# Reordering the opening of a gated cross-attention and mixture-of-experts layer

### What is the reference?

```python
x = x + tanh(g_xattn) * xattn(layernorm(x), ctx, Wq, Wk, Wv, Wout, bout)
x = x + tanh(g_ffn)  * moe(layernorm(x), gate_w, w_gate, w_up, w_down, ws_*)
# xattn: q = x @ Wq; k, v = ctx @ Wk, ctx @ Wv; softmax(q k^T / 8) v, then @ Wout + bout
# moe:   top-2 of softmax(x @ gate_w), sum of w_e * (silu(x@w_gate[e]) * (x@w_up[e])) @ w_down[e], plus the shared one
```

### What does the change do?

In SyncE's loads, the context and Wk go ahead of Wq. The rows of x of batch 1 get a load and a semaphore of their own, and the other six batches' rows are loaded behind Wv, the two gates, Wout and the bias; the gates and the bias move from GpSimd's queue to SyncE's. The zero fills of `kz` and `vz` are split between VectorE and GpSimd and put at their heads. In the opening, TensorE, ScalarE and VectorE treat the context and the keys before the queries. Batch 1's transposes are made in the opening rather than in step 0, and its queries go to the banks BC0 and BD; the first context's transposes go to BE. The semaphores of the split matrices become four each. TensorE turns the identity (`keep_busy`) at four places of the opening and once, 26 times, in step 0.

```diff
@@ SyncE @@
-            load_matrix(0, wq, KT)
             load_context(0)
             load_matrix(1, wk, CT)
-            sp.dma_start(rows[:, QT:T], x_rows[:, QT:T]).then_inc(s_x, 16)
+            load_matrix(0, wq, KT)
+            sp.dma_start(rows[:, QT:2 * QT], x_rows[:, QT:2 * QT]).then_inc(s_x1, 16)
             load_matrix(2, wv, CT)
+            sp.dma_start(gx[:, 0:1], g_xattn.partition_broadcast(P)).then_inc(s_g, 16)
+            sp.dma_start(gx[:, 1:2], g_ffn.partition_broadcast(P)).then_inc(s_g, 16)
             load_matrix(3, wo, MT)
+            sp.dma_start(bias[:], bout.partition_broadcast(P)).then_inc(s_b, 16)
+            sp.dma_start(rows[:, 2 * QT:T], x_rows[:, 2 * QT:T]).then_inc(s_x, 16)
@@ GpSimd @@
-            pool.dma_start(gx[:, 0:1], g_xattn.partition_broadcast(P)).then_inc(s_g, 16)
-            pool.dma_start(gx[:, 1:2], g_ffn.partition_broadcast(P)).then_inc(s_g, 16)
-            pool.dma_start(bias[:], bout.partition_broadcast(P)).then_inc(s_b, 16)
+            nc.gpsimd.memset(f32(kz[:, LO]), 0.0).then_inc(kz_zero, 1)
+            nc.gpsimd.memset(f32(vz[:]), 0.0).then_inc(vz_zero, 1)
...
             prepare(0)
-            nc.gpsimd.memset(f32(kz[:]), 0.0).then_inc(zero_ready, 1)
-            nc.gpsimd.memset(f32(vz[:]), 0.0).then_inc(zero_ready, 1)
+            pool.wait_ge(xn_ready, 1)
             nc.gpsimd.memset(pad[:], 0.0).then_inc(pad_ready, 1)
@@ banks and steps @@
+        def begun_early(b):
+            return isinstance(b, int) and b == 1
+        def query_banks(n):
+            return (BC0, BD) if begun_early(n) else (BA0, BA1)
+        def context_bank(g):
+            return BE if isinstance(g, int) and g == 0 else BC1
...
-                if has(b + 1):
+                if has(b + 1) and not begun_early(b + 1):
                     transposes(b + 1)
...
                 if has(b + 1):
                     projections(b + 1, 1)
+                if begun_early(b + 1):
+                    keep_busy(26, BC1)
@@ ScalarE, opening @@
+            transposed_context(0)
+            matrix_high(1)
             matrix_high(0)
             transposed(0)
-            matrix_high(1)
-            transposed_context(0)
-            act.wait_ge(s_g, 32)
-            nc.scalar.activation(tg[:], gx[:], ACT.Tanh).then_inc(tanh_ready, 1)
+            projected_keys(0)
             projected(0, 0)
             projected(0, 1)
             matrix_high(2)
-            projected_keys(0)
+            transposed(1)
             matrix_high(3)
+            act.wait_ge(s_g, 32)
+            nc.scalar.activation(tg[:], gx[:], ACT.Tanh).then_inc(tanh_ready, 1)
@@ VectorE, opening @@
+            nc.vector.memset(f32(kz[:, HI]), 0.0).then_inc(kz_zero, 1)
             dve.wait_ge(s_x0, 16)
             statistics(0)
+            transposed_context(0)
             layer_norm(0)
+            matrix_low(1)
             matrix_low(0)
             transposed(0)
-            matrix_low(1)
-            transposed_context(0)
+            dve.wait_ge(s_x1, 16)
+            statistics(1)
+            dve.wait_ge(kz_zero, 2)
+            projected_keys(0, 0)
+            projected_keys(0, 1)
             projected(0, 0)
             projected(0, 1)
-            dve.wait_ge(s_x, 16)
-            statistics(1)
+            layer_norm(1)
             matrix_low(2)
-            projected_keys(0, 0)
-            projected_keys(0, 1)
-            layer_norm(1)
+            transposed(1)
             matrix_low(3)
             dve.wait_ge(tanh_ready, 1)
+            dve.wait_ge(s_x, 16)
@@ TensorE @@
+            def keep_busy(n, bank):
+                for _ in range(n):
+                    nc.tensor.transpose(bank[:, 0:P], ident[:], ident[:])
...
             def projections(n, h):
                 pe.wait_ge(xT_lo, n + 1)
-                if has(n - 1):
+                if has(n - 1) and not begun_early(n):
                     pe.wait_ge(exp_ready, QT * n - 1)
...
             def turn(b):
                 pe.wait_ge(norm_ready, QT * b + QT)
                 pe.wait_ge(v_lo, b + 1)
+                if isinstance(b, int) and b == 0:
+                    pe.wait_ge(q_lo, 4)
...
+            keep_busy(12, BB0)
+            context_transposes(0)
+            keep_busy(5, BB0)
             transposes(0)
-            context_transposes(0)
+            keep_busy(3, BB0)
+            projected_keys(0)
             projections(0, 0)
             projections(0, 1)
-            projected_keys(0)
+            transposes(1)
             values(0, 0)
+            keep_busy(4, BD)
             over_batches(pe, step)
```

More of the change, by code:

```diff
@@ L180, in build @@
         const_ready = sem("const_ready")
-        zero_ready = sem("zero_ready")
+        kz_zero, vz_zero = sem("kz_zero"), sem("vz_zero")
         tanh_ready = sem("tanh_ready")
         bias_ready = sem("bias_ready")
-        whi_ready = sem("whi_ready")
-        wlo_ready = sem("wlo_ready")
+        whi_ready = [sem(f"whi_ready{n}") for n in range(4)]
+        wlo_ready = [sem(f"wlo_ready{n}") for n in range(4)]
         stat_step = sem("stat_step")
@@ L206, in build @@
         s_x0 = sem("s_x0")
+        s_x1 = sem("s_x1")
         sp_passed = sem("sp_passed")
@@ L529, in _ @@
                                         ALU.subtract).then_inc(w_lo[g], 1)
-            pool.wait_ge(wlo_ready, 4)
+            for n in range(4):
+                pool.wait_ge(wlo_ready[n], 1)
             for k in range(TOP):
@@ L627, in matrix_high @@
                 act.wait_ge(s_w[n], 16)
-                nc.scalar.copy(w[:, HI].rearrange("p k n -> p (k n)"), wstage[0:part, n]).then_inc(whi_ready, 1)
+                nc.scalar.copy(w[:, HI].rearrange("p k n -> p (k n)"), wstage[0:part, n]).then_inc(whi_ready[n], 1)
             def transposed(n):
@@ L635, in transposed_context @@
                 act.wait_ge(cT_done, n + 1)
-                nc.scalar.copy(cT[:, HI].rearrange("p k s -> p (k s)"), BC1[0:CP, 0:CT * 2 * M]).then_inc(cT_hi, 1)
+                nc.scalar.copy(cT[:, HI].rearrange("p k s -> p (k s)"), context_bank(n)[0:CP, 0:CT * 2 * M]).then_inc(cT_hi, 1)
             def projected(n, i):
                 act.wait_ge(q_done, 2 * n + i + 1)
-                nc.scalar.mul(qT[:, HI, 2 * i:2 * i + 2].rearrange("p k s -> p (k s)"), (BA0, BA1)[i], SCALE) \
+                nc.scalar.mul(qT[:, HI, 2 * i:2 * i + 2].rearrange("p k s -> p (k s)"), query_banks(n)[i], SCALE) \
                     .then_inc(q_hi, 1)
@@ L644, in projected_keys @@
                 act.wait_ge(k_done, n + 1)
-                act.wait_ge(zero_ready, 1)
+                act.wait_ge(kz_zero, 2)
                 for a in range(2):
@@ L660, in values @@
                 act.wait_ge(v_done, b + 1)
-                act.wait_ge(zero_ready, 2)
+                act.wait_ge(vz_zero, 1)
                 v = vz[:, HI].rearrange("p (g a) (c d) -> p g (a c) d", a=2, c=2)[:, :, 0:4:3]
@@ L809, in matrix_low @@
                 w, part = ((wq_s, P), (wk_s, CP), (wv_s, CP), (wo_s, P))[n]
-                dve.wait_ge(whi_ready, n + 1)
-                low(flat(w[:, LO]), wstage[0:part, n], flat(f32(w[:, HI])), wlo_ready)
+                dve.wait_ge(whi_ready[n], 1)
+                low(flat(w[:, LO]), wstage[0:part, n], flat(f32(w[:, HI])), wlo_ready[n])
             def statistics(n):
@@ L837, in transposed_context @@
                 dve.wait_ge(cT_hi, n + 1)
-                low(flat(cT[:, LO]), BC1[0:CP, 0:CT * 2 * M], flat(f32(cT[:, HI])), cT_lo)
+                low(flat(cT[:, LO]), context_bank(n)[0:CP, 0:CT * 2 * M], flat(f32(cT[:, HI])), cT_lo)
             def projected(n, i):
@@ L843, in projected @@
                 nc.vector.scalar_tensor_tensor(
-                    out=flat(qT[:, LO, part]), in0=(BA0, BA1)[i], scalar=SCALE, in1=flat(f32(qT[:, HI, part])),
+                    out=flat(qT[:, LO, part]), in0=query_banks(n)[i], scalar=SCALE, in1=flat(f32(qT[:, HI, part])),
                     op0=ALU.mult, op1=ALU.subtract).then_inc(q_lo, 1)
@@ L1169, in transposes @@
                 i.then_inc(xT_done, 1)
+            def keep_busy(n, bank):
+                for _ in range(n):
+                    nc.tensor.transpose(bank[:, 0:P], ident[:], ident[:])
             def context_transposes(g):
                 pe.wait_ge(s_c, 16 * g + 16)
-                pe.wait_ge(xT_lo, 2 * g + 1)
+                if not isinstance(g, int) or g > 0:
+                    pe.wait_ge(xT_lo, 2 * g + 1)
                 for k in range(CT):
                     for n in range(2):
-                        i = nc.tensor.transpose(BC1[0:CP, (k * 2 + n) * M:(k * 2 + n + 1) * M],
+                        i = nc.tensor.transpose(context_bank(g)[0:CP, (k * 2 + n) * M:(k * 2 + n + 1) * M],
                                                 crow[:, n, k * CP:(k + 1) * CP], ident[0:M, 0:M])
@@ L1190, in projections @@
                 pe.wait_ge(xT_lo, n + 1)
-                if has(n - 1):
+                if has(n - 1) and not begun_early(n):
```

(10 more changed lines are left out.)

### What did one profiled run look like?

How to read it: one execution, slowest core, us unless ns; L and a number is a source line. 1 busy time by engine, 2 the same in 40 slices (tenths; PEclk the granted TensorE clock), 3 DMA queues, 4 the chain that set the end, 5 groups by cost and what they waited for, 6 DMA issues and landing times.

```text
span 473.3 us, 10440 instructions
## 1 busy us (share of the span) xinstructions
PE 429.4 (91%) x3544; PEld 420.9 (89%) x3544; DVE 304.1 (64%) x529; ACT 269.4 (57%) x612; POOL 285.3 (60%) x250
## 2 busy tenths in 40 slices
PE   0769989999999888899989999999999999999980
PEld 0659989989989888899989999999999999999980
DVE  5566587787776665775435765765765765765750
ACT  1346856847748765523325666676676666666540
POOL 7204406515324262067763488888888888888872
PEclk9967999999999999999999999999999999999996
DMA  5999910010000002879873233333343333333232
GB/s 165 250 359 286 244 49 23 2 38 22 0 24 1 24 24 71 286 243 287 295 270 112 68 56 56 61 62 56 61 61 56 64 58 56 65 57 57 45 38 30
DMA packets 41846, 48.28 MB, mean 102 GB/s; under 512 B 3324, under 2 KB 35516, under 8 KB 41820
## 3 DMA queue, kind: packets, MB, share of 16 engines
q1 hardware_dynamic: 33548, 37.55, 27.6%
q0 software_dynamic: 8272, 10.39, 13.8%
HBM read 27.14 MB, written 20.79 MB: 101 GB/s over the span
## 4 chain that ended last, share of the span: by engine, by line
PE 65%; DMA 12%; issue 7%; DVE 6%; ACT 4%; POOL 2%; SPq 2%; POOLq 1%; DVEq 0%; ACTq 0%
PE psum L1185 45%; PE psum L1372 14%; DMA out_dram<-ys 6%; DMA xr<-in_L_xattn_Wv_dram 4%; ACT prob L655 3%; PE psum L1291 2%; DVE pT L806 2%; PE psum L1238 1%; POOL out_dram L600 1%; PE psum L1276 1%; PE psum L1167 1%; DVE stats L891 1%; DMA out_dram<-ys,meta 1%; DMA xin<-xg 1%; PE psum L1267 1%
## 5 line engine op out<-in xcount | busy, mean ns | idle before, releaser
L1185 PE MATMUL psum<-tx,wgu 128*128 128x256 f32 x1488 | 187.4, 282 | 2.7 <-issue 1.9
L1185 PEld LDWEIGHTS psum<-tx,wgu 128*128 128x128 f32 x1488 | 178.6, 188 | 3.4 <-issue 2.5
L600 POOL DMA_INDIRECT out_dram<-ys,meta x46 | 89.0, 1934 | 29.9 <-DVE ys L1109 19.3
L1372 PE MATMUL psum<-wdn,hs 128*128 128x256 f32 x744 | 96.6, 279 | 2.3 <-DVE hs L806 1.5
L1372 PEld LDWEIGHTS psum<-wdn,hs 128*128 128x128 f32 x744 | 90.9, 188 | 2.5 <-issue 2.5
L694 ACT ACTIVATE hid<-psum 128x512 f32<-128x512 f32 x62 | 37.1, 599 | 92.4 <-PE psum L1185 92.4
L922 DVE TENSOR_TENSOR psum<-hid,psum 128x512 f32<-128x512 f32 x62 | 43.0, 694 | 67.9 <-ACT hid L694 67.6
L577 POOL TENSOR_TENSOR wgu<-raw,wgu 128x1024 fp32r<-128x1024 f32 x23 | 67.5, 2934 | 7.6 <-ACT wgu L686 7.6
L475 POOL TENSOR_TENSOR prob<-prob,rden 128x960 f32<-128x960 f32 x16 | 28.7, 1792 | 60.9 <-DVE rden L861 60.6
L806 DVE TENSOR_TENSOR hs<-psum,hs 128x512 fp32r<-128x512 f32 x62 | 42.5, 686 | 21.6 <-ACT hs L698 21.6
L686 ACT CAST wgu<-raw 128x1024 fp32r (+1 forms) x48 | 50.0, 1047 | 0.0
(11 more groups left out here) (148 smaller groups left out, 623.6 us busy)
## 6 DMA issues: line engine op xcount, KB each, us to landing
xg<-pad SPq DMA_DIRECT2D x23, 258.0 KB, 7.5
xin<-xg SPq DMA_DIRECT2D x23, 258.0 KB, 2.8
raw<-in_L_ffn_w_gate_dram SPq DMA_DIRECT2D x8, 512.0 KB, 5.8
raw<-in_L_ffn_w_up_dram SPq DMA_DIRECT2D x8, 512.0 KB, 7.0
raw<-in_L_ffn_w_down_dram SPq DMA_DIRECT2D x8, 512.0 KB, 8.7
out_dram<-rows SPq DMA_DIRECT2D x8, 256.0 KB, 2.1
ys<-out_dram SPq DMA_DIRECT2D x8, 256.0 KB, 2.8
out_dram<-ys SPq DMA_DIRECT2D x8, 256.0 KB, 4.3
```

The lines of the kernel that those rows point to most:

```text
L600: pool.indirect_dma_start(out=out, out_offset=bass.IndirectOffsetOnAxis(ap=meta[:, p, j, 0:1].bitcast(U32), axis=0), in_=ys[:, p, j], in_o ...
L1185: i = nc.tensor.matmul(dst, lhs(a, k), rhs(c, k), start=(n == 0 and u == 0), stop=(n == len(ks) - 1 and u == 2))
L1372: i = nc.tensor.matmul(YB[j], hs[h][:, a, m, j * P:(j + 1) * P], wdn[h][:, c, m], start=(h == 0 and m == 0 and u == 0), stop=(h == 1 and m ...
```

### How long did it take before?

| What | Value |
|---|---|
| time, median of 3 runs | 472.86 us (472.0 to 473.83) |
| time of the profiled execution | 475.04 us |
| its span | 473.3 us |
| TensorE busy | 429.4 us (91%) |
| VectorE busy | 304.1 us (64%) |
| ScalarE busy | 269.4 us (57%) |
| GpSimd busy | 285.3 us (60%) |
| chain that ended last, by engine | PE 65%, DMA 12%, issue 7%, DVE 6%, ACT 4% |

### What was expected?

The opening was taken to be bound by the order in which data and split matrices arrive, not by TensorE's work. Savings of 5.3 and 2.5 us, about 7.8, carried to the end, gave 465.0 us, range 460.5 to 470.0.

### Faster or slower?

The edit saved 1.2% of the run time.

| Kernel | median us | ratio to the kernel before, 95% interval |
|---|---|---|
| before | 472.43 (471.57 to 473.83, 4 runs) | |
| changed | 466.91 (465.92 to 469.66, 4 runs) | 0.9879 (0.984 to 0.9917) |

The change makes the kernel 1.2% faster, some 5.5 us. The profiled executions lie further apart than the medians: 475.04 us before and 467.26 after, with spans of 473.3 and 465.6. The one before is above all four timed runs, so its marks may lie late.

The account below looks back on a forecast made before the run.

Parts of the forecast that it names:

- 5.3 up to the first row maximum: Opening, before the first batch's softmax: VectorE reaches the first row maximum at about 25 us rather than 30.35, saving 5.3 us.
- 2.5 from there to the first turning of probabilities: First batch, between first row maximum and first turning of probabilities: 2.5 of the 11.25 us counted as saved.
- the slow normalisation: Opening, VectorE's first normalisation: 5.85 us where the next takes 0.74; moving the zero fills ahead removes some 5.1 us.
- the wait for the values' matrix: Opening, TensorE: out of work until that matrix lands at 22.5 us; its wait in front of the first scores is removed.
- the forecast of about 25: Opening, VectorE: first row maximum at about 25 us rather than 30.35, held by the load of x issued last.
- the second batch's transposes no longer stand before the exponentials: Step 0: this, and projections (5.46 us) no longer waiting for a scores bank, save 2.5 us after the first maximum.
- the values' matrix is late because 1.75 MB of x stand ahead of it: Opening loads: the values' matrix lands at 22.5 us, 19.15 us after its issue, behind 1.75 MB of x.
- the first maximum is held by the x rows queued last: Start of the step: it now waits for 1.5 MB of x, issued last, which holds the first maximum at about 25 us.
- the strongest way to end slower: Opening: x rows queued last land after 33 us, the first maximum starts later, time about 476 us; slower given 0.05.
- The turns of the identity: TensorE's waits: the turns fill them and cost nothing if they end before the normalised probabilities come.

### Why was the prediction right in its size, and where its steps failed?

The prediction was 465.0 us, in a range of 460.5 to 470.0; measured were 466.91. It counted 7.8 us: 5.3 up to the first row maximum (VectorE's, with which the first batch's softmax starts) and 2.5 from there to the first turning of probabilities (TensorE's transposes of the softmax's result). By the traces these were 4.73 us (30.35 to 25.62) and 1.73 (11.05 to 9.32), and by the medians the whole was 5.5 us. So each term was somewhat too large, and the traces' sum of 6.5 is still above the medians' difference: the traced execution of the kernel before took 475.04 us, more than any of its four timed runs. Both things that the prediction removed, the slow normalisation and the wait for the values' matrix, were rightly named. Its reason for the second was a part at most, and what it thought would hold the new opening was wrong. That 25.62 us came so near the forecast of about 25 is in part luck: with the same order and loads, and only the later turns left out, the first maximum came at 23.91, in an execution in which TensorE's first products were quicker.

**The main cause.** In the kernel before, two separate things held the opening, and each hid the other. VectorE's first normalisation took 5.85 us beside GpSimd's zero fills, and the values' matrix landed only at 22.5 us. With the fills alone put behind the normalisation, the first maximum came at 28.98 us, 1.37 earlier, since ScalarE then waited 5.66 us for the matrix. With the three small loads (two gates and the bias) alone moved away from the head of GpSimd's queue, the matrix came in time, but the first maximum came at 29.64 us, 0.71 earlier, since the normalisation still took 5.78 us. With both (there the fills stand first on GpSimd and VectorE), it came at 25.82 us, 4.53 earlier, more than the two apart (2.08). TensorE's clock does not explain this: the products of queries, keys, values and scores together took 14.5, 14.5, 14.1 and 14.1 us in these four traces (before, fills alone, loads alone, both). The times agree in kind, 0.9975, 0.998 and 0.9948 of before, but the intervals of all three reach 1.000, so the main cause rests on the traces and on the reverse run: the changed kernel with the fills put back lost the whole gain (1.0018, against 0.9879). The new opening is worth about half of the change's gain of 1.2%: the changed kernel without the early second batch and without the 26 turns of the identity in step 0 (products whose result nobody reads) ran at 0.994 (0.991 to 0.997).

**The other half** lies in the second batch's early start (its transposes in the opening, its queries ahead of the exponentials' end) together with the turns of the identity in step 0. The prediction's step, that the second batch's transposes no longer stand before the exponentials and its queries no longer wait for a bank of the scores, agrees with the traces: the exponentials begin 1.20 us after the first maximum instead of 2.84, and the queries are done long before the first turning instead of right in front of it. It was sized at 2.5 us and came to 1.73. Without both the ratio was 0.994, without the turns alone 0.9935, with both 0.9879; with the turns kept and the second batch late it was 0.9983, in part since the turns then stood for about 1.5 us in the way of the first turning. How the half divides between them is not settled: by the ratios nearly all of it hangs on the turns, by single traces the turns are worth 1.05 us and the early start 0.8 (30.21 to 29.39 us, from the first maximum to the second turning), and each of those lies within what the clock's swing does to one trace.

**The step "the values' matrix is late because 1.75 MB of x stand ahead of it" was a part of the reason at most.** With 1.5 MB of x put ahead of the matrix again in the changed kernel, it took 11.3 us from issue to landing instead of 7.7; but its cast did not wait at all, and the time was 0.9884 of before. In the old order the larger delay was another, a trough: between 5 and 9 us the DMA engines were only 0.33 busy. With the two gates' loads and the bias's moved away from 1.9 us on GpSimd's queue, and x ahead as it was, the share was 1.04 and the matrix took 13.2 us instead of 19.1. The trough was there in both traces that have these loads at the head (0.33 and 0.40) and in neither of the two old-order traces that have not (1.00 and 1.04). Why they slow loads on another queue no run here shows, and x behind the matrix in the old order was not run.

**The step "the first maximum is held by the x rows queued last" failed.** Those rows were issued at 6.3 us, took 13.1 us to land and were there at 19.4 us, before they were needed; the wait that the trace names in front of the first maximum is 1.11 us for TensorE's scores. The chain ran from the keys' matrix through keys and queries, which took 5.45 and 4.07 us on TensorE. The fear that stood as the strongest way to end slower, x landing after 33 us, was far off.

**The normalisation was rightly named, and its 5.1 us wrongly booked as a saving on its own.** Taken away alone it gave 1.37 us at the first maximum. In the changed order, where the values' matrix is not waited for, it is worth nearly all of it: with the fills put back the normalisation ended 4.49 us later, the first maximum came 5.07 us later, and the time was 1.0018 of before.

The Trainium skill bears on it: the page "SBUF — State Buffer", section "Who interferes with whom", says that VectorE and GpSimd share a pair of SBUF ports as an exclusive lock: a VectorE instruction in a mode that uses both of its port pairs, which `tensor_scalar` can enter, and a GpSimd instruction block each other, and the second waits for the other's whole instruction. The traces agree: two `tensor_scalar` took 5.85, 5.78 and 5.25 us beside the fills, 0.72 to 0.74 us without them. Not every VectorE instruction is held: in the changed kernel its own zero fill (1.66 us) ran beside GpSimd's (1.69 us for the same size).

**The keys ahead of the queries** were not run alone, and no run shows a gain from them: the old order with fills and small loads moved reached the first maximum at 25.82 us, the changed kernel at 25.62, with 14.1 us of products ahead of it in either, and the times were 0.9948 of before with those two moved in the old order and 0.994 with the whole new opening. The interval of the first (0.9895 to 1.0) leaves room for a small part.

**The turns of the identity** were forecast to cost nothing and to fill waits, and the clock at 1.00 was left out of the sum. Without those of step 0, TensorE was idle for 5.21 us, the granted clock fell (0.72 on average between 30 and 36 us), and the first turning took 3.30 us instead of 1.93. The opening's turns were not taken out alone. What they are worth stays open: of the six traces that have them, the first 24 products of the keys took 2.93 or 2.94 us in three and 4.86 to 5.46 in the others.

### What carries over to other kernels?

When two delays meet in an opening, the chain of waits names only the one that ended last; removing either alone may give little (here 1.37 and 0.71 us) and both a lot (4.53), so try them together before calling either harmless. A slow instruction whose like is eight times quicker elsewhere in the same trace, and a dip in the DMA share while loads are still outstanding, are worth a look at what another engine does or has just issued at that moment. A large load ahead of a small one costs only what the small one's reader then waits for.

### What did the runs show of the hardware that was not expected?

Three small loads (0.5, 0.5 and 128 KB) went with microseconds lost by the large ones of another queue: with them issued on GpSimd's queue from 1.9 us on, the share of the DMA engines between 5 and 9 us was 0.33 and 0.40, and the load of the values' matrix took 19.1 and 18.2 us. Issued on the same queue from 6 or from 11 us on, they left that stretch at 1.00 and 1.04, and the load took 14.6 and 13.2 us. On SyncE's queue, in the changed kernel, a shorter trough followed them (0.63 between 9 and 11 us).

TensorE's clock in the opening differs between executions of the same instructions. After the same 20 turns of the identity and the same transposes, the 24 products of the keys took 2.93 us in the trace with x loaded ahead of the values' matrix and 5.45 in the changed kernel's own; the first maxima lie 2 us apart. The profile gives the granted clock as 1.00 in both. With the fills put back, the same products took 5.46 us at a stated 0.50. So in the opening of a trace the instructions' own durations can tell more than that column.

The Trainium skill, page "TensorE: Matmul & The Clock Gate", section "Part 4: PE-mode transpose", says that the full clock does not engage for transposes. The runs here speak against it, though not all of them. With 26 transposes in the wait the granted clock stayed at 1.00 and the next turning took 1.93 us, in the changed kernel and with x loaded ahead; without them the clock fell and the turning took 3.30. In a third trace with them, that with the fills put back, the clock fell all the same (0.59 during the turning, 3.10 us).
